# A four-stage graph network on one core: VectorE makes every sixth group of one-hots in the ordered first sum, and the row ends leave the ring in one copy

**Profiler page.** How to read it: one execution, slowest core, us unless ns; L and a number is a source line. 1 busy time by engine, 2 the same in 40 slices (tenths; PEclk the granted TensorE clock), 3 DMA queues, 4 the chain that set the end, 5 groups by cost and what they waited for, 6 DMA issues and landing times. The chain is left out here.

```text
span 8036.3 us, 109001 instructions
## 1 busy us (share of the span) xinstructions
PE 4781.2 (59%) x18373; PEld 3623.9 (45%) x18373; DVE 5426.2 (68%) x18478; ACT 1330.5 (17%) x3907; POOL 5817.1 (72%) x6107
## 2 busy tenths in 40 slices
PE   3344439955665656556666658888846666644444
PEld 2333327734443444444444435555545555533333
DVE  6655548856666566667999988888875555644444
ACT  3222227700000000003333321111110000100000
POOL 5777779867777677776777747777747777477776
PEclk7666659977777777777777765555567777855555
DMA  3422225522222222222222223333334444322222
GB/s 98 83 79 79 76 76 141 123 66 56 55 55 52 66 56 55 55 52 63 54 55 54 55 62 82 82 79 81 73 84 109 108 108 108 92 56 56 55 55 64
DMA packets 516658, 594.40 MB, mean 74 GB/s; under 512 B 137469, under 2 KB 408663, under 8 KB 515943
## 3 DMA queue, kind: packets, MB, share of 16 engines
q0 software_dynamic: 181792, 379.48, 19.7%
q1 hardware_dynamic: 316812, 203.24, 9.4%
q10 hardware_dynamic: 17354, 4.66, 0.4%
HBM read 498.99 MB, written 88.30 MB: 73 GB/s over the span
## 5 line engine op out<-in xcount | busy, mean ns | idle before, releaser
L1601 PE MATMUL PS<-RB,RING 128*128 128x256 f32 x4780 | 1501.0, 475 | 882.9 <-DMA RING<-TAB,IDX 774.9
L2157 POOL DMA_INDIRECT RING<-TAB,IDX x1556 | 1478.3, 950 | 549.1 <-issue 464.6
L1601 PEld LDWEIGHTS PS<-RB,RING 128*128 128x128 f32 x4780 | 1086.1, 237 | 1294.7 <-issue 738.0
L946 DVE TENSOR_TENSOR RA<-RA,PS 128x256 f32 x1612 | 666.6, 414 | 632.1 <-PE PS L1601 602.7
L2139 POOL DMA_INDIRECT ROWD<-RB,IDX x830 | 827.3, 997 | 275.9 <-issue 242.4
L2157 POOL DMA_INDIRECT RING<-TABN,IDX x816 | 771.2, 945 | 349.2 <-issue 237.0
L2157 POOL DMA_INDIRECT RING<-TABM,IDX x802 | 757.5, 944 | 322.5 <-issue 239.0
L2170 POOL DMA_INDIRECT RING<-TABQ,IDX x806 | 762.0, 945 | 289.0 <-issue 234.4
L946 DVE TENSOR_TENSOR RB<-RB,PS 128x128 f32 x1660 | 467.7, 282 | 538.6 <-PE PS L1601 535.6
L929 DVE TENSOR_SCALAR RB<-IOTA,KEY,WE 128x256 f32<-128x256 f32 x1612 | 727.0, 452 | 101.3 <-ACT RA L1928 43.6
L1601 PE MATMUL PS<-OH,RING 128*128 128x128 f32 x2176 | 549.8, 389 | 386.5 <-DMA RING<-TABM,IDX 381.0
(11 more groups left out here) (433 smaller groups left out, 9353.3 us busy)
## 6 DMA issues: line engine op xcount, KB each, us to landing
RC<-in_edge_attr_dram SPq DMA_DIRECT2D x830, 64.0 KB
RING<-ROWD SPq DMA_DIRECT2D x201, 264.0 KB
RING<-TAB SPq DMA_DIRECT2D x1792, 0.5 KB
RING<-TAB ACTq DMA_DIRECT2D x1792, 0.5 KB
RC<-TAB SPq DMA_DIRECT2D x1792, 0.5 KB
RC<-TAB ACTq DMA_DIRECT2D x1792, 0.5 KB
RC<-TABN ACTq DMA_DIRECT2D x1792, 0.5 KB
RB<-KRD SPq DMA_DIRECT2D x52, 512.0 KB, 4.2
```

The costliest lines, as they stand in the source:

```text
L946: v.tensor_tensor(sl, sl, sums_of(k, weighted), ALU.add).then_inc(s_ad, 1)
L1601: m = t_.matmul(sums_of(t, wide), rows, ramp, start=True, stop=True)
L2157: p.indirect_dma_start(GD[:, t % SLOTS, :], None, table, bass.IndirectOffsetOnAxis(ap=idx[:, t:t + 1], axis=0)).then_inc(s_ring[t // 4 % 1 ...
```

**Starting point.**

| what | value |
|---|---|
| time, median of 3 runs (lowest to highest) | 8047.87 us (8039.45 to 8048.62) |
| the profiled execution: its own time, its span | 8038.05 us, 8036.3 us |
| mean granted TensorE clock | 0.688 of full speed |
| busy: TensorE (PE) | 4781.2 us (59%) |
| busy: VectorE (DVE) | 5426.2 us (68%) |
| busy: ScalarE (ACT) | 1330.5 us (17%) |
| busy: GpSimd (POOL) | 5817.1 us (72%) |

**Task.**

```python
def _wgc_layer(h, W, rel_w, heads, rels, tails):
    msg = rel_w[rels][:, None] * h[tails]
    agg = jax.ops.segment_sum(msg, heads, num_segments=N_ENT) + h
    return jnp.tanh(agg @ W)
x = _wgc_layer(em_entity, W1, re_attention_weight, heads, rels, tails)   # the ordered first sum
x = _wgc_layer(x, W2, re_attention_weight, heads, rels, tails)
x = _wgc_layer(x, W3, re_attention_weight, heads, rels, tails)
...
```

**Change tried.** VectorE makes the one-hots of quads 4 and 11 of every twelve, four quads ahead, after the last add of a quad; ScalarE keeps the other even quads (0, 2, 6, 8, 10) and GpSimd the other odd ones (1, 3, 5, 7, 9). The three copies of a quad's row ends become one copy of 128x12 into a holding place (SC1, SC2 and the free part of OH, 296 tiles each), and `ends_apart` splits it into IDX0, KEY0 and WE0 with nine copies after the pass, between the merge and `row_places`. The semaphore counts follow.

```diff
@@ -167,6 +167,7 @@
         s_land = [sem(f"attr_land{i}") for i in range(4)]
         s_ring = [sem(f"rows_land{i}") for i in range(12)]
         s_quad = [sem(f"rows_in{i}") for i in range(8)]
+        s_ohv = sem("onehots_v")
         s_oh, s_mm, s_ad = sem("onehots"), sem("summed"), sem("added")
         nrm = [Count(sem(f"norm{i}")) for i in range(4)]
         s_root, s_tr, s_te = sem("roots"), sem("transposed"), sem("evacuated")
@@ -415,6 +416,15 @@
                 return OHW12[:, t % 12, :]
             return OHN8[:, t % 12, :] if t % 12 < 8 else OHN4[:, t % 12 - 8, :]
 
+        NQ0 = -(-NT0 // 4)
+        BY_V = [q for q in range(NQ0) if q % 12 in (4, 11)]
+        BY_A = [q for q in range(0, NQ0, 2) if q not in BY_V]
+        BY_P = [q for q in range(1, NQ0, 2) if q not in BY_V]
+
+        def row_end(t):
+
+            return (SC1[:, :], SC2[:, :], OHF[:, 128:1024])[t // 296], 3 * (t % 296)
+
         def first_one_hot(t):
 
             return RB[:, t % 24 * WN:t % 24 * WN + WN]
@@ -893,9 +903,16 @@
             def row_ends(t):
 
                 n, s = min(4, NT0 - t), t % SLOTS0
-                v.tensor_copy(KEY0[:, t:t + n], RG0[:, s:s + n, 128]).then_inc(s_ext, 1)
-                v.tensor_copy(IDX0[:, t:t + n], RG0[:, s:s + n, 129]).then_inc(s_ext, 1)
-                v.tensor_copy(WE0[:, t:t + n], RG0[:, s:s + n, 130]).then_inc(s_ext, 1)
+                ends, at = row_end(t)
+                v.tensor_copy(ends[:, at:at + 3 * n].rearrange("p (t k) -> p t k", k=3), RG0[:, s:s + n, 128:131]).then_inc(s_ext, 1)
+
+            def ends_apart():
+
+                for t in range(0, NT0, 296):
+                    n = min(296, NT0 - t)
+                    ends = row_end(t)[0][:, 0:3 * n].rearrange("p (t k) -> p t k", k=3)
+                    for k, columns_ in enumerate((IDX0, KEY0, WE0)):
+                        v.tensor_copy(columns_[:, t:t + n], ends[:, :, (1, 0, 2)[k]]).then_inc(s_ext, 1)
 
             def ordered_pass():
 
@@ -908,12 +925,20 @@
                         v.wait_ge(s_ad, t - 1)
                     sl = (ACC, ACC2)[t % 2][:, bass.ds(w * WN, WN)]
                     v.tensor_tensor(sl, sl, sums_of(t, True), ALU.add).then_inc(s_ad, 1)
+                    q = t // 4 + 4
+                    if t % 4 == 3 and q in BY_V:
+                        landed(v, SUM0, 4 * q)
+                        for i in range(4 * q, min(4 * q + 4, NT0)):
+                            o = v.tensor_scalar(first_one_hot(i), IOTA[:, :], RG0[:, i % SLOTS0, 128:129], None, ALU.is_equal)
+                        o.then_inc(s_ohv, 1)
                 v.wait_ge(s_ad, NT0)
                 for k in range(5):
                     sl = slice(k * 5 * WN, (k + 1) * 5 * WN)
                     v.tensor_tensor(ACC[:, sl], ACC[:, sl], ACC2[:, sl], ALU.add).then_inc(misc.sem, misc.one(f"merged{k}"))
                 own_done(misc)
-                v.wait_ge(s_ext, 3 * -(-NT0 // 4))
+                v.wait_ge(s_ext, NQ0)
+                ends_apart()
+                v.wait_ge(s_ext, NQ0 + 9)
                 row_places(SUM0 + 1, IDX0, s_ext, lambda: 1)
 
             def sum_pass(i, acc, tab, key, weighted=False, own_terms=False, also=None):
@@ -1582,7 +1607,10 @@
                         t_.matmul(PS[5][:, 0:128], RA[:, sl], WTR[0], start=True, stop=False)
                         t_.matmul(PS[5][:, 0:128], ONES[0:1, :], ROWS[0:1, 0:128], start=False, stop=True).then_inc(s_own_t, 1)
                     if t % 4 == 0 and i == SUM0:
-                        t_.wait_ge(s_ohp if t // 4 % 2 else s_oha, t // 8 + 1)
+                        q = t // 4
+                        for made, quads in ((s_ohv, BY_V), (s_oha, BY_A), (s_ohp, BY_P)):
+                            if q in quads:
+                                t_.wait_ge(made, quads.index(q) + 1)
                         landed(t_, i, t)
                         if t >= 12:
                             t_.wait_ge(s_ad, t - 8)
@@ -1896,24 +1924,25 @@
                         a_.wait_ge(s_late_put, 64)
                     turned(0, c - 10, ACC)
 
-            def distances(q):
-                if q >= 4:
-                    a_.wait_ge(s_oha, q // 2 - 1)
+            def distances(j):
+                q = BY_A[j]
+                if j >= 2:
+                    a_.wait_ge(s_oha, j - 1)
                 landed(a_, SUM0, 4 * q)
                 for t in range(4 * q, min(4 * q + 4, NT0)):
-                    d = a_.activation((OHB, OHT)[q // 2 % 2][:, t % 4, :], IOTA[:, :], ACT.Abs, bias=RG0[:, t % SLOTS0, 128:129],
+                    d = a_.activation((OHB, OHT)[j % 2][:, t % 4, :], IOTA[:, :], ACT.Abs, bias=RG0[:, t % SLOTS0, 128:129],
                                       scale=-1.0)
                 d.then_inc(s_dist, 1)
 
             distances(0)
-            for q in range(0, -(-NT0 // 4), 2):
-                if 4 * q + 8 < NT0:
-                    distances(q + 2)
-                a_.wait_ge(s_dist, q // 2 + 1)
+            for j, q in enumerate(BY_A):
+                if j + 1 < len(BY_A):
+                    distances(j + 1)
+                a_.wait_ge(s_dist, j + 1)
                 if q >= 6:
                     a_.wait_ge(s_mm, q - 5)
                 for t in range(4 * q, min(4 * q + 4, NT0)):
-                    o = a_.activation(first_one_hot(t), (OHB, OHT)[q // 2 % 2][:, t % 4, :], ACT.Relu, bias=1.0, scale=-1.0)
+                    o = a_.activation(first_one_hot(t), (OHB, OHT)[j % 2][:, t % 4, :], ACT.Relu, bias=1.0, scale=-1.0)
                 o.then_inc(s_oha, 1)
 
             for layer in range(3):
@@ -2139,7 +2168,7 @@
                 p.indirect_dma_start(ROWD, bass.IndirectOffsetOnAxis(ap=POSI[:, t:t + 1], axis=0), STG[:, t % 16, :],
                                      None).then_inc(s_put[t // 4 % 4], 16)
 
-            for q in range(1, -(-NT0 // 4), 2):
+            for q in BY_P:
                 landed(p, SUM0, 4 * q)
                 if q >= 6:
                     p.wait_ge(s_mm, q - 5)
@@ -2159,6 +2188,7 @@
 
             for layer in range(1, 3):
                 p.wait_ge(s_tab, TAB_PUT[f"h{layer}"])
+                p.wait_ge(s_ext, NQ0 + 9)
                 gathers(SUM0 + layer, TAB[layer], IDX0)
 
             p.wait_ge(s_tab, TAB_PUT["q"])
@@ -2290,7 +2320,7 @@
                 s_.wait_ge(r, sum(16 * min(4, NTL - 4 * q) for q in range(i, NQ, 4)))
             for q in range(-(-NT0 // 4)):
                 if q >= 8:
-                    s_.wait_ge(s_ext, 3 * (q - 7))
+                    s_.wait_ge(s_ext, q - 7)
                 n, s = min(4, NT0 - 4 * q), 4 * q % SLOTS0
                 s_.dma_start(RG0[:, s:s + n, :], ROWD[512 * q:512 * q + 128 * n, :].rearrange("(a p) d -> p a d", p=128)).then_inc(
                     s_quad[q % 8], 16)
@@ -2298,7 +2328,7 @@
             def put_rows(table, src_v, k0, k1, s):
                 s_.dma_start(table.rearrange("(t p) d -> p t d", p=128)[:, k0:k1, :], src_v[:, k0:k1, :]).then_inc(s, 16)
 
-            s_.wait_ge(s_ext, 3 * -(-NT0 // 4) + 2)
+            s_.wait_ge(s_ext, NQ0 + 11)
             put_places(SUM0 + 1)
             load_places(PL_SRC, 4, 64)
             for layer in range(2):
```

**Effect.** About level: a run takes 0.23% more time than it did.

The changed kernel takes 8062.56 us (median of 33 runs, 8052.58 to 8077.66) against 8043.08 us before (33 runs beside them): ratio 1.0023, 95% interval 1.0017 to 1.0028. It is slower by 0.23%; 8034 us was forecast, and the outcome "slower" had been given a chance of 0.06. The profiled execution has a span of 8055.1 us, 18.8 us more than before (8036.3 us).

A forecast was written before the change was run, and what follows sets the result against it. It took GpSimd to bound the ordered first sum, then TensorE with VectorE almost as full, at 1.80 us per quad: 16 us saved over 202 quads, 3 us given back for nine copies, net 13 us, so 8034 us, range 8022 to 8048.

The forecast's parts named there:

- GpSimd is the bound and VectorE at 91% has slack: Ordered first sum: GpSimd, 96% busy, needs 1.8 us per quad; with five of twelve quads 1.5 us, and drops out.
- VectorE's sum: Ordered first sum: VectorE's busy 1.72 us per quad, with copies saved and one-hots added, comes to about 1.8 us.
- the copies' saving: Row-end copies in the ordered first sum: one copy replacing three (0.22 us) saves about 0.14 us per quad.
- priced the one-hots at 0.33 us: VectorE in the ordered first sum: eight one-hots per twelve quads, each priced like an add, cost 0.22 us per quad.
- TensorE's floor near 1.75 us per quad: Ordered first sum: TensorE is the next bound after GpSimd; two quads in a row followed each other in 1.75 us.
- the nine copies on the path: After the sum, before `row_places`: the nine copies of `ends_apart` delay the put of the places, costing 3 us.
- The rival named in the prediction: Ordered first sum: VectorE's one-hot bursts delay adds 1.3 us, PSUM fills, a quad takes 1.92 us; 8059 us; slower 0.06.

**Why the prediction was wrong.**

The kernel became 0.23% slower where 0.16% faster was forecast, and slower by over 0.2% had a chance of 0.06. The time was lost in the ordered first sum, which in the profiles went from 380.5 to 400.1 us (2.4 us more went to the nine copies behind it). In a second profile of a kernel with the same instructions as the one before the sum took 386.1 us, so differences of 6 us or less between rows of this table are not safe.

| kernel | ratio to before (95%) | us per quad | the sum, us |
|---|---|---|---|
| before | 1 | 1.887 | 380.5 |
| one copy alone | 0.9969 (0.9957 to 0.998) | 1.773 | 357.7 |
| one copy, quad 11 on VectorE | 0.9967 (0.9956 to 0.9979) | 1.730 | 349.0 |
| one copy, quads 4 and 11, ScalarE's order mended | 0.9993 (0.9983 to 1.0002) | 1.860 | 373.9 |
| one copy, quad 4 on VectorE | 1.0004 (0.9995 to 1.0014) | 1.935 | 387.1 |
| the change | 1.0023 (1.0017 to 1.0028) | 1.992 | 400.1 |
| one-hots of quads 4 and 11 alone, three copies | 1.0043 (1.0029 to 1.0057) | 2.091 | 419.1 |

- **The main cause of the slowdown: ScalarE's program order.** ScalarE makes the one-hots of a quad in two steps, distances and then relu, and takes the distances of its next quad before it writes the one-hots of the present one. With quad 4 of twelve gone to VectorE, the next quad after 2 is 6, four on, and its load has only just been started. The one-hots of quad 2 then stand behind a wait for that load; TensorE waited 13 times, 28 us, in 310 us of the sum, and its granted clock fell to 0.50 (1.2 GHz) for 24 us of the whole sum, which costs up to 12 us more. With these two pieces of work swapped at quad 2 alone, and nothing else changed, the ratio went from 1.0023 to 0.9993 and the sum from 400.1 to 373.9 us. The prediction counted how much work each engine has and put this wait at nothing: it did not ask in what order ScalarE would meet its quads. VectorE has a part in the wait, since the late load starts only after one of its copies: with quad 4 alone on VectorE, half of the bursts, the 13 waits came to 23.2 us instead of 28.0 us. No run separates that part.
- **"GpSimd is the bound and VectorE at 91% has slack": wrong, and the failed step of the forecast gain.** The prediction took GpSimd (96% busy) for the bound, so that giving VectorE some of its work would save 16 us. VectorE's other 9% were register loads of window numbers, 0.65 us of idle time before every fourth quad, which do not count as busy; beside them it waited for 0.6 us in 310 us. The measured test: one copy for three, with GpSimd's half of the one-hots left alone, took a quad from 1.887 to 1.773 us and the kernel to 0.9969. GpSimd's 96% had been the pace that VectorE's copies set, since they release the loads: GpSimd's only waits there were for loads, 14.1 us in 310 us, and with the one copy alone it was 100% busy. The Trainium skill, "DMA: Bandwidth & Descriptors", section "Latency and other measured facts", gives a floor of about 600 ns for a register load; the trace agrees, with 1.10 us for each load of 16 registers, 0.65 us of it idle.
- **Three terms of VectorE's sum were wrong.** The prediction took its 1.72 busy us per quad, less 0.14 us for the copies, plus 0.22 us for the one-hots, as 1.80 us. It left out the register loads, 0.65 / 4 = 0.16 us per quad. It took the copies' saving from one quad in which the three cost 0.22 us; on average they cost 0.375 us and the one copy 0.12 us, so the saving was 0.25 us. And it priced the one-hots at 0.33 us, like an add. In the changed kernel a burst of four took 1.75 us on average, and as little as 1.30 us:

```profile
1400.36 1.95 DVE L932 TENSOR_SCALAR RB<-IOTA,RING 128x256 f32<-128x256 f32 x4
```

```profile
1592.44 1.30 DVE L932 TENSOR_SCALAR RB<-IOTA,RING 128x256 f32<-128x256 f32 x4
```

  That is 1.75 x 2 / 12 = 0.29 us per quad instead of 0.22. With these terms the sum is 1.72 + 0.16 - 0.25 + 0.29 = 1.92 us. With ScalarE's order mended a quad took 1.860 us: a third of the register loads (14 of 42 in 166 quads) then fell behind a burst and left no gap, which is worth 0.05 us. So both quads on VectorE gave 1.860 us per quad, bound by VectorE, against 1.773 us without them. From 0.9969 the one-hots took the kernel back to 0.9993 (0.9983 to 1.0002), so even without ScalarE's waits the sum lost 6.6 us (380.5 to 373.9) where 16 us were forecast.
- **Right:** TensorE's floor near 1.75 us per quad (1.730 us measured where it was busy without a gap); and the nine copies on the path, 2.4 us for the 3 us forecast. That the one copy helps was right too, but it was taken for a side term; alone it gave 0.31%, on the engine that was the bound.
- **The rival named in the prediction**, VectorE's bursts holding back its adds until PSUM is full, is not what made the change slower: TensorE had no wait for the adds there. With quad 11 alone, half of the bursts, no time was lost against the copy alone, and with quad 4 alone the waits of TensorE were for ScalarE. That its 8059 us lies within 4 us of the 8062.56 us measured is luck. With ScalarE's order mended it does appear, in small: TensorE waited 14.6 us in 310 us for the adds, at the longest 1.1 us and after the bursts.

What stays open: no run lengthened VectorE's work in the kernel before by a known amount without touching ScalarE or GpSimd; the one that was to do so with a second register load had no such load in its trace. That VectorE was the bound rests on its work and register loads filling the 1.887 us of a quad, and on the run with the copy alone, which also starts the loads of the next rows earlier.

**What to carry to other kernels.**

Before work is moved to an engine that looks 9% idle, look at what its idle time is: equal gaps at a regular step, here 0.65 us every fourth quad, can be register loads, and then the engine is full. When a round of work is dealt out anew, write down for each engine the order in which it meets the items, not only how many it has: an engine that looks ahead by one item looks ahead farther when an item is taken out, and everything behind that wait stands still. Price a small operation by its mean in the stage and not by one clean instance: three copies were 0.22 us in the rows that the forecast used and 0.375 us on average. And time the two halves of a change apart: here the copy alone gives 0.31%, and the one-hots take back more than that.

**What the runs showed of the hardware.**

- In the changed kernel the granted clock fell from 1.00 to 0.50 after seven of sixteen idle gaps of TensorE, though it was busy for some 20 us between them. The seven gaps were 1.9 to 2.7 us long; the nine without a fall were 1.9 to 2.8 us, so their length alone does not decide it.
- Three small copies on VectorE (128x4 f32) took 0.21 to 0.22 us, from the first one's start to the next add, in all 24 quads of the kernel before in which GpSimd was idle meanwhile. In the 170 quads in which GpSimd was busy throughout they took 0.21 to 0.57 us, 0.39 us on average.
- VectorE's one-hots of 128x256 f32 took 0.33 us (333 ns) at the least and 0.68 us at most in the changed kernel. Of its 33 bursts of four, the 29 with GpSimd busy throughout took 1.66 to 2.05 us and the four with GpSimd idle for a part 1.30, 1.41, 1.46 and 1.87 us. Section "1. Specifications" of the "GPSIMD Engine Reference" in the Trainium skill has GpSimd and VectorE contend for their shared SBUF interfaces in some modes; the trace agrees in that copies and bursts stretch, but no run here took GpSimd away.
- A load of 16 registers on VectorE took 1.10 us (1095 to 1118 ns, 41 of them) and left VectorE idle for 0.65 us. It is not counted as busy.
